# Other positions for the relu pairs and for the turned context block in a hand-scheduled attention ring

## The chip, the cores and the metric

The kernel runs on one core of one Trainium2 chip. The metric is the device time of one execution in microseconds (us); a profile of one execution shows every engine's instructions with their start times.

## The reference

One block of a network over 4096 tokens with 256 features: linear attention (exp features) with a residual and a layernorm, then a transformer layer: layernorm, softmax attention with 16 heads of width 16 over all 4096 tokens, output projection, and a mixture of 8 experts of which each token uses 2, and a last layernorm. The part that matters here is the softmax attention:

```python
h = _layernorm(x, ln1_g, ln1_b)
q = (h @ Wq).reshape(Bb, Ss, H, Dh)          # H = 16, Dh = 16, Ss = 4096
k = (h @ Wk).reshape(Bb, Ss, H, Dh)
v = (h @ Wv).reshape(Bb, Ss, H, Dh)
scores = jnp.einsum('bqhd,bkhd->bhqk', q, k) / jnp.sqrt(jnp.float32(Dh))
attn = jax.nn.softmax(scores, axis=-1)
ctx = jnp.einsum('bhqk,bkhd->bqhd', attn, v).reshape(Bb, Ss, Dd)
```

## The kernel before

`program` runs stages one after the other: `linear_attention`, `softmax_attention`, `output_projection`, `routing`, `dispatch`, `experts`, `combine`. The change touches constants that only `softmax_attention` uses.

**The ring.** Work goes in 128 chunks (16 heads x 8 chunks of 512 queries). Keys are held in two sides of 2048, the first at partitions 0 and up, the second at 64 and up, so that two matmuls of 48 or 50 rows are issued as a pair. A chunk has 16 slots, t = 0 to 15, written out by hand. In slot t TensorE does, in this order:

- `scores(c, t)` (L661): two matmuls give the scores of 256 keys against 512 queries, into one of two halves of `s_ps`. It waits until the exp of slot t - 2 has read that half. ScalarE then takes one exp over 128 x 1024 (L742) into `probs`.
- `max_pair(c + 2, t)` (L653): two matmuls (k = 0 and 1, one for each side of the keys) give the scores again, with queries on the partitions, for the chunk two ahead. Each fills a block of `m_ps`, which has three banks: block b lies in bank b % 3. VectorE takes the maximum of each block into `unit_max` (L776). The maxima are needed as two extra rows of `q_stage` before that chunk's scores.
- a visit of `values` (L676) in the slots of `SLOTS` = 10 to 24, where 16 to 24 are slots 0 to 8 of the next chunk: `probs` times the values, accumulated in `o_ps`. Visit 0, in slot 10, is 512 queries wide, the others 256; slot 9 has none. A float32 matmul shows as two records, so a visit is 8.
- in slot `TURN_SLOT`, `turn_o` (L686): four small float32 matmuls turn the finished context `o_here` into block `TURN_BLOCK` of the same three banks. VectorE copies it out (`copy_ctx`, L784), after the pair of its slot.

**Blocks.** A chunk has 33 blocks (`RING_BLOCKS`): 32 of the pairs and one of the turn, so that bank numbers repeat in each chunk. `block_of` gives a pair's block: 2t + k, and one more for slots after `TURN_SLOT`. A matmul into block b waits until block b - 3 has been read. VectorE counts its reads, in order, in `m_read`.

**Relu pairs.** In slots of `RELU_PAIRS`, the k = 0 matmul uses `kd_ring`, which holds the difference of the keys of the two sides, so that its block is the difference of the two score blocks. ScalarE takes its relu into `excess` (L729, in `excess_pair`), ahead of the exp of the same slot. VectorE then makes one operation over the k = 1 block plus `excess` with the maximum (L770) instead of two maxima: max(a, b) = b + relu(a - b). The relu frees the k = 0 block by `excess_ready`; VectorE frees the k = 1 block, and adds 2 to `m_read`:

```python
past = [r for r in RELU_PAIRS if block_of(r, 0) in (b - 3, b - 3 + RING_BLOCKS)]
if past and c * RING_BLOCKS + b > 2:
    done = sum(r < t for r in RELU_PAIRS)
    pe.wait_ge(excess_ready, it * (PAIR * len(RELU_PAIRS)) + (c * len(RELU_PAIRS) + done))
elif c * RING_BLOCKS + b > 2:
    pe.wait_ge(m_read, it * (PAIR * RING_BLOCKS) + (c * RING_BLOCKS + b - 2))
```

VectorE's order in a chunk is pair 0, `tile_max` of the chunk before (L791, `FINISH_SLOTS` 0), pair 1, pair 2, the transpose of the split maxima (L794, `FINISH_SLOTS` 2), pair 3, and so on; the copy of the turned context stands behind the pair of `TURN_SLOT`. ScalarE's is (relu,) exp for each slot, with the copy of `o_ps` (L733) behind the exp of slot 8. SyncE sends the transposed maxima to `q_stage` in 16 small transfers (L528) and stores the context (L533, L535). The first two chunks' max pairs run alone, ahead of the ring, and the last two chunks of the ring have none beside them, so 126 chunks carry both.

Of the kernel before, what the change touches and what calls it, by code (L numbers as in the profile page):

```python
# [55 lines left out]

VISITS = ((0, 0, CHUNK),) + tuple((p, lo, lo + HALF) for p in range(1, UNITS // 2) for lo in (0, HALF))
SLOTS = tuple(range(10, 25))
COPY_SLOT, TURN_SLOT = 8, 10
RELU_PAIRS = (1, 3)  # L60
FINISH_SLOTS = (0, 2)
RING_BLOCKS = 2 * UNITS + 1
TURN_BLOCK = 2 * TURN_SLOT + 2
# [6 lines left out]
def block_of(t, k):  # L70
    return 2 * t + k + (1 if t > TURN_SLOT else 0)
# [384 lines left out]
def softmax_attention(nc, dram, keep):  # L456

    with ExitStack() as ctx:
# [171 lines left out]
        def _(pe):  # L630
# [8 lines left out]
            def max_pair(it, c, t):  # L639
# [4 lines left out]
                for k, at in enumerate((0, TOP_ROW)):  # L644
                    b = block_of(t, k)
# [6 lines that stand above are left out]
                    ring = kd_ring if k == 0 and t in RELU_PAIRS else k_ring  # L652
                    nc.tensor.matmul(m_ps[:, b % 3, :], q_stage[at:at + SROWS, col:col + P],  # L653
# [69 lines left out]
        def _(act):  # L723
            act.preload_act_table(ACT.Exp)

            def excess_pair(n, t):

                act.wait_ge(m_done, n * (2 * UNITS) + (2 * t + 1))
                nc.scalar.activation(excess[:, :], m_ps[:, block_of(t, 0) % 3, :], ACT.Relu).then_inc(excess_ready, 1)  # L729
# [5 lines left out]
            def chunk(i, ahead, first=False):  # L735
                for t in range(UNITS):
                    if ahead and t in RELU_PAIRS:
                        excess_pair(i + LEAD, t)
# [7 lines left out]
            for n in range(LEAD):  # L746
                for t in RELU_PAIRS:
                    excess_pair(n, t)
# [931 lines left out]
```

## Time and profile before

| | us |
|---|---|
| three runs | 3922.61, 3912.91, 3909.77 |
| median | 3912.91 |
| the profiled execution | 3922.61 |
| its span, first to last instruction | 3920.8 |
| TensorE / VectorE / ScalarE / GpSimd busy in the span | 3528.2 / 2914.5 / 2613.0 / 696.1 |
| mean granted TensorE clock over the span | 0.937 |

The busy times are sums over stages with different limits. The max pairs run from 319.7 us to 3002 us of the span, so the ring is about two thirds of it.

### The profile page before, as it was taken

How to read it: one execution, taken by the hardware profiler on the slowest of the kernel's cores; microseconds unless marked ns; L12 is line 12 of the kernel's file. 1: busy time of each engine (PE TensorE's matmuls, PEld its weight loads, DVE VectorE, ACT ScalarE, POOL GpSimd, SP SyncE). 2: the span in 40 equal slices, each digit the busy share in tenths (PEclk: the TensorE clock that was granted, in tenths of full speed). 3: DMA queues.
4: the chain of work that ended last, by engine and by line, in shares of the span. 5: the costliest groups of instructions: out<-in, count | busy, mean ns of one | idle time of the engine just before them, and what ended most of it. 6: DMA issues, size and time to landing. Idle time of an engine off the chain costs nothing. (4 is left out here: it accounts for less than half of the span.)

```text
span 3920.8 us, 87382 instructions
## 1 busy us (share of the span) xinstructions
PE 3528.2 (90%) x29108; PEld 1918.7 (49%) x29108; DVE 2914.5 (74%) x5522; ACT 2613.0 (67%) x3037; POOL 696.1 (18%) x703
## 2 busy tenths in 40 slices
PE   8477999999999999999999999999999706999990
PEld 4243444444444444444444444444444605999980
DVE  1636999999999999999999999999996522333335
ACT  2132888888888888888888888888888103555540
POOL 0000000000000000000000000000000357888856
PEclk8595999999999999999999999999999757999995
DMA  3242010101101011010101101011000623444424
GB/s 95 81 161 51 12 25 14 24 13 26 24 13 26 13 24 25 13 24 13 26 16 21 26 12 25 14 24 25 14 12 7 204 102 126 146 136 138 142 83 133
DMA packets 158897, 206.66 MB, mean 53 GB/s; under 512 B 50064, under 2 KB 123664, under 8 KB 153232
## 3 DMA queue, kind: packets, MB, share of 16 engines
q1 hardware_dynamic: 140128, 173.78, 16.5%
q0 software_dynamic: 6336, 16.79, 1.4%
q10 hardware_dynamic: 12144, 12.06, 0.9%
q8 instruction: 202, 3.31, 0.4%
q14 instruction: 87, 0.71, 0.1%
HBM read 134.59 MB, written 66.85 MB: 51 GB/s over the span
## 5 line engine op out<-in xcount | busy, mean ns | idle before, releaser
L742 ACT ACTIVATE probs<-s_ps 128x1024 f32<-128x1024 f32 x2048 | 2056.1, 1026 | 408.6 <-PE s_ps L661 380.2
L776 DVE TENSOR_REDUCE unit_max<-m_ps 128x1 f32<-128x512 f32 x3584 | 2250.1, 686 | 57.1 <-PE m_ps L653 56.9
L676 PE MATMUL o_ps<-probs,v_here 128*32 128x256 f32 (+1 forms) x15360 | 1282.8, 406 | 0.5 <-ACT probs L742 0.5
L661 PE MATMUL s_ps<-q_stage,k_ring 50*128 50x512 f32 x4096 | 1024.4, 493 | 0.5
L653 PE MATMUL m_ps<-k_ring,q_stage 48*128 48x512 f32 x3840 | 963.6, 421 | 46.8 <-DMA q_stage<-qs_dram 25.9
L661 PEld LDWEIGHTS s_ps<-q_stage,k_ring 50*128 50x128 f32 x4096 | 384.2, 184 | 765.1 <-issue 646.2
L653 PEld LDWEIGHTS m_ps<-k_ring,q_stage 48*128 48x128 f32 x3840 | 619.9, 187 | 163.6 <-DVE unit_max L776 134.1
L676 PEld LDWEIGHTS o_ps<-probs,v_here 128*32 128x32 f32 x15360 | 303.2, 108 | 505.7 <-issue 502.7
L597 POOL TENSOR_TENSOR neg_max<-no_max,tile_max 128x4 f32<-128x4 f32 x127 | 25.3, 199 | 2447.9 <-DVE tile_max L791 2447.9
L1509 DVE TENSOR_TENSOR hidden_low<-h_ps,hidden_high 128x512 fp32r<-128x512 f32 x184 | 127.3, 692 | 366.4 <-ACT hidden_high L1473 366.4
L1469 ACT ACTIVATE h_ps<-h_ps,b_here 128x512 f32<-128x512 f32 x184 | 121.4, 660 | 255.4 <-PE h_ps L1406 255.4
L770 DVE CUSTOM_DVE_ANT_0 excess<-m_ps,excess 128x512 f32<-128x512 f32 x256 | 177.1, 692 | 151.2 <-ACT excess L729 150.8
L729 ACT ACTIVATE excess<-m_ps 128x512 f32<-128x512 f32 x256 | 153.0, 598 | 95.3 <-PE m_ps L653 88.1
L1418 PE MATMUL y_ps<-w_low,hidden_high 128*128 128x256 f32 x736 | 208.8, 284 | 0.0
L1418 PE MATMUL y_ps<-w_high,hidden_high 128*128 128x256 f32 x736 | 207.3, 282 | 0.0
L1418 PE MATMUL y_ps<-w_high,hidden_low 128*128 128x256 f32 x736 | 206.2, 280 | 0.0
L1406 PE MATMUL h_ps<-m_high,w_high 128*128 128x512 f32 x368 | 150.4, 409 | 4.3 <-issue 4.1
L1406 PE MATMUL h_ps<-m_high,w_low 128*128 128x512 f32 x368 | 145.8, 396 | 0.0
L1406 PE MATMUL h_ps<-m_low,w_high 128*128 128x512 f32 x368 | 145.2, 395 | 0.0
L1365 POOL TENSOR_TENSOR w_high<-w_in,zero 128x1024 fp32r<-128x1024 f32 x44 | 130.0, 2975 | 69.3 <-PEq L1437 61.5
L1418 PEld LDWEIGHTS y_ps<-w_high,hidden_high 128*128 128x128 f32 x736 | 138.0, 188 | 7.9
L1418 PEld LDWEIGHTS y_ps<-w_low,hidden_high 128*128 128x128 f32 x736 | 138.1, 188 | 7.4
(184 smaller groups left out, 2433.2 us busy)
## 6 DMA issues: line engine op xcount, KB each, us to landing
w_in<-in_W SPq DMA_DIRECT2D x46, 1024.0 KB, 4.9
q_stage<-max_turned SPq DMA_DIRECT2D x2048, 0.5 KB
q_stage<-qs_dram SPq DMA_DIRECT2D x768, 32.0 KB, 1.9
k_ring<-ks_dram SPq DMA_DIRECT2D x96, 128.0 KB, 4.3
slots_dram<-zero_rows SPq DMA_DIRECT2D x24, 512.0 KB, 6.7
rows_e<-slots_dram SPq DMA_DIRECT2D x24, 512.0 KB, 3.9
y_slots_dram<-y_out ACTq DMA_DIRECT2D x23, 512.0 KB, 4.3
qs_dram<-parts SPq DMA_DIRECT2D x16, 512.0 KB, 2.7
```

The lines of the kernel that those rows point to most:

```text
L653: nc.tensor.matmul(m_ps[:, b % 3, :], q_stage[at:at + SROWS, col:col + P], ring[at:at + SROWS, par, key:key + CHUNK], start=True, stop=Tru ...
L661: last = nc.tensor.matmul(s_ps[:, t % 2, k, :], k_ring[at:at + AROWS, par, P * t:P * t + P], q_stage[at:at + AROWS, buf * CHUNK:buf * CHUN ...
L676: last = nc.tensor.matmul(o_ps[at:at + SQ, lo:hi], v_here[:, par, first_tile(t) + 2 * k, :], probs[:, t, k, lo:hi], start=(pair == 0), sto ...
L729: nc.scalar.activation(excess[:, :], m_ps[:, block_of(t, 0) % 3, :], ACT.Relu).then_inc(excess_ready, 1)
L742: nc.scalar.activation(probs[:, t, :, :], s_ps[:, t % 2, :, :], ACT.Exp).then_inc(exp_done, 1)
L770: nc.vector.tensor_tensor_reduce(excess[:, :], m_ps[:, block_of(t, 1) % 3, :], excess[:, :], 1.0, LEAST, ALU.add, ALU.max, unit_max[:, b, ...
L776: nc.vector.tensor_reduce(unit_max[:, b, qt, 2 * j + k:2 * j + k + 1], m_ps[:, block_of(t, k) % 3, :], AX.X, ALU.max).then_inc(m_read, 1 + ...
L1365: nc.gpsimd.tensor_tensor(w1_high[:, b, half, :, :], w1[:, half, :, :], zero[:, :].unsqueeze(2).to_broadcast([P, FT, P]), ALU.add).then_in ...
L1406: last = nc.tensor.matmul(h_ps[:, f % 2, :], w[:, b, half, f, :], m[:, b, half, :], start=(half == 0 and n == 0), stop=(half == HALVES - 1 ...
L1418: last = nc.tensor.matmul(y_ps[:, b, t // 2, D * (t % 2):D * (t % 2) + D], h[:, f % 4, cols], w[:, b, f, :], start=(f == 0 and n == 0 and ...
L1469: nc.scalar.activation(h_ps[:, f % 2, :], h_ps[:, f % 2, :], ACT.Gelu_apprx_tanh, bias=b1_here[:, b, f:f + 1]).then_inc(h_read, 1)
L1509: nc.vector.tensor_tensor(hidden_low[:, f % 4, :], h_ps[:, f % 2, :], hidden_high[:, f % 4, :].bitcast(F32), ALU.subtract).then_inc(low_do ...
```

## The change

Two lines of constants. The pairs that go by way of ScalarE's relu are those of slots 2, 5, 11 and 14 instead of 1 and 3, and the context is turned in slot 11 instead of 10. `block_of`, `TURN_BLOCK` and all waits follow from these: the turned block is now block 24, between those of pair 11 (22 and 23) and of pair 12 (25 and 26), where it was 22, between pair 10 (20 and 21) and pair 11 (23 and 24).

```diff
 SLOTS = tuple(range(10, 25))
-COPY_SLOT, TURN_SLOT = 8, 10
-RELU_PAIRS = (1, 3)
+COPY_SLOT, TURN_SLOT = 8, 11
+RELU_PAIRS = (2, 5, 11, 14)
 FINISH_SLOTS = (0, 2)
 RING_BLOCKS = 2 * UNITS + 1
 TURN_BLOCK = 2 * TURN_SLOT + 2
```

## Rows read from the trace of the kernel before

**Rows 1.** Busy time by stretch: the pairs ahead of the ring, one whole chunk.

```profile
core 0: us, PE busy (x) PEld busy (x) DVE busy (x) ACT busy (x) POOL busy (x), PEclk, DMA share, GB/s
320.00:369.00 49.00, 46.41 (x99) 23.52 (x97) 44.85 (x83) 11.08 (x14) 1.10 (x6) 0.50 0.02 5
1494.95:1515.89 20.94, 20.80 (x198) 9.50 (x194) 19.36 (x36) 17.39 (x20) 0.55 (x3) 1.00 0.06 13
```

**Rows 2.** Groups by line: count, busy us, mean ns, idle before and its releasers.

```profile
L776 DVE TENSOR_REDUCE unit_max<-m_ps 128x1 f32<-128x512 f32 x3584 | 2250.1, 686 | 57.1 <-PE m_ps L653 56.9
L742 ACT ACTIVATE probs<-s_ps 128x1024 f32<-128x1024 f32 x2048 | 2056.1, 1026 | 408.6 <-PE s_ps L661 380.2
...
L653 PEld LDWEIGHTS m_ps<-k_ring,q_stage 48*128 48x128 f32 x3840 | 619.9, 187 | 163.6 <-DVE unit_max L776 134.1 <-issue 26.7 <-DVE unit_max L770 1.3
...
L770 DVE CUSTOM_DVE_ANT_0 excess<-m_ps,excess 128x512 f32<-128x512 f32 x256 | 177.1, 692 | 151.2 <-ACT excess L729 150.8 <-PE m_ps L653 0.4
```

**Rows 3.** Weight loads, slots 4 and 5: start, length, [idle before <-what ended it].

```profile
1500.18 0.19 PEld L661 LDWEIGHTS s_ps<-q_stage,k_ring 50*128 50x128 f32 x2 [0.41 <-issue]
1500.29 0.19 PEld L653 LDWEIGHTS m_ps<-k_ring,q_stage 48*128 48x128 f32 x2
...
1501.41 0.19 PEld L661 LDWEIGHTS s_ps<-q_stage,k_ring 50*128 50x128 f32 x2 [0.41 <-ACT probs L742]
```

**Rows 4.** Weight loads of slots 1 to 4, with the relu pairs 1 and 3.

```profile
1517.15 0.19 PEld L661 LDWEIGHTS s_ps<-q_stage,k_ring 50*128 50x128 f32 x2 [0.41 <-issue]
...
1518.39 0.18 PEld L661 LDWEIGHTS s_ps<-q_stage,k_ring 50*128 50x128 f32 x2 [0.41 <-issue]
...
1519.63 0.19 PEld L661 LDWEIGHTS s_ps<-q_stage,k_ring 50*128 50x128 f32 x2 [0.41 <-ACT probs L742]
...
1520.14 0.18 PEld L653 LDWEIGHTS m_ps<-k_ring,q_stage 48*128 48x128 f32 x1 [0.22 <-DVE unit_max L776]
...
1521.14 0.19 PEld L661 LDWEIGHTS s_ps<-q_stage,k_ring 50*128 50x128 f32 x2 [0.41 <-issue]
```

**Rows 5.** ScalarE and VectorE in the same slots.

```profile
1517.91 0.60 ACT L729 ACTIVATE excess<-m_ps 128x512 f32<-128x512 f32 x1 [0.38 <-PE m_ps L653]
1518.41 1.94 ACT L742 ACTIVATE probs<-s_ps 128x1024 f32<-128x1024 f32 x2
...
1517.26 0.68 DVE L776 TENSOR_REDUCE unit_max<-m_ps 128x1 f32<-128x512 f32 x1
1517.86 0.17 DVE L791 TENSOR_REDUCE tile_max<-unit_max 128x4 f32<-128x32 f32 x1
1518.78 0.69 DVE L770 CUSTOM_DVE_ANT_0 excess<-m_ps,excess 128x512 f32<-128x512 f32 x1 [0.75 <-ACT excess L729]
...
1519.40 1.28 DVE L776 TENSOR_REDUCE unit_max<-m_ps 128x1 f32<-128x512 f32 x2
1520.60 0.23 DVE L794 STREAM_TRANSPOSE max_turned<-max_parts 128x64 f32<-128x64 f32 x1
1521.27 0.69 DVE L770 CUSTOM_DVE_ANT_0 excess<-m_ps,excess 128x512 f32<-128x512 f32 x1 [0.44 <-ACT excess L729]
```

**Rows 6.** Weight loads of slots 9 to 11, with the wide visit and the turn.

```profile
1506.45 0.19 PEld L661 LDWEIGHTS s_ps<-q_stage,k_ring 50*128 50x128 f32 x2 [0.41 <-issue]
...
1506.90 0.19 PEld L661 LDWEIGHTS s_ps<-q_stage,k_ring 50*128 50x128 f32 x2
...
1507.96 0.18 PEld L653 LDWEIGHTS m_ps<-k_ring,q_stage 48*128 48x128 f32 x1 [0.46 <-DVE unit_max L776]
...
1509.28 0.13 PEld L686 LDWEIGHTS m_ps<-o_here,gather 128*32 128x32 f32 x4 [0.30 <-issue]
1509.61 0.19 PEld L661 LDWEIGHTS s_ps<-q_stage,k_ring 50*128 50x128 f32 x2 [0.20 <-issue]
```

**Rows 7.** VectorE from slot 11 on: the copy of the turned block, pairs 11 to 0.

```profile
1509.85 0.29 DVE L784 TENSOR_SCALAR ctx_stage<-m_ps 128x128 f32<-128x128 f32 x1
1510.38 7.56 DVE L776 TENSOR_REDUCE unit_max<-m_ps 128x1 f32<-128x512 f32 x12 [0.25 <-PE m_ps L653]
```

## The prediction, made before the changed kernel was run

> **What bounds the kernel now.** First the busy shares by stretch [rows 1]. In one chunk of the ring, 20.94 us, TensorE is busy for 20.80, VectorE for 19.36, ScalarE for 17.39, at the full clock (1.00, which is 2.4 GHz). No engine has much room by that view, and TensorE's busy time is modelled, so it doesn't say who sets the pace. Then the groups by line [rows 2]: TensorE's loads for the max matmuls sat idle for 134.1 us until VectorE had read a block, and VectorE sat idle for 150.8 us until a relu of ScalarE was done, over 256 of them: 0.59 us each. So VectorE waits at each relu pair, and TensorE waits for VectorE. Then the order of time, slot by slot. I write S(t) for the time at which slot t loads the weights of its scores.
>
> An ordinary slot whose second max load isn't held takes 1.23 us: 1500.18 to 1501.41, with the two max loads together from 1500.29 [rows 3]. Slot 9, without a visit, takes 0.45 (1506.45 to 1506.90); slot 10, with the wide visit and the turn, takes 2.71 (1506.90 to 1509.61), and its second max load stands until 1507.96 for VectorE [rows 6]. Slot 3, 1519.63 to 1521.14, takes 1.51, its second max load held until 1520.14 [rows 4]. From these rows come the terms:
>
> - a held slot: the next slot starts 1.00 after the second max load (1520.14 to 1521.14) [rows 4]; this passes 1.23 when the load is over 0.24 behind S.
> - slot 10: the next slot starts 1.65 after that load (1507.96 to 1509.61) [rows 6]. The turn's last loads start 0.33 ahead of the end. About 0.11 of that also stands between an ordinary visit and the next scores, so I give the turn 0.22 (bounds 0.11 and 0.33).
> - VectorE: twelve maxima in 7.56 us, or 0.61 to 0.63 from one to the next [rows 7]; one takes 0.69 to free its block [rows 2], and the load that waits comes 0.05 later. Where VectorE has caught up, the first maximum of a slot starts at S + 0.77 (1509.61 to 1510.38) [rows 6, 7].
> - a relu pair: relu at S + 0.76 (1517.15 to 1517.91) for 0.60; VectorE's operation at S + 1.63 (1518.78), so 0.27 behind the relu's end; VectorE's next one 0.62 later (1519.40) [rows 4, 5].
>
> The last point decides. An ordinary pair leaves VectorE free at S + 2.0 (0.77 + two times 0.61); a relu pair, where VectorE has nothing else to do meanwhile, at S + 2.25. It saves VectorE an operation and makes it later. The maximum of slot r + 1 then ends at S(r) + 2.95, and the second max load of slot r + 2, whose bank it frees, goes at S(r) + 3.0, though slot r + 2 starts at S(r) + 2.47: a load 0.5 behind, and 0.28 us lost. Slot 3 shows just that behind relu pair 1. Pair 3 costs next to nothing in the same terms, since slot 3 is already long while its relu isn't late. Run through all 16 slots with these terms, the old order gives 20.97 us a chunk; the row says 20.94.
>
> **The change, slot by slot.** Nothing else moves: same matmuls, same exps. ScalarE gets two more relus a chunk, at 0.5 us from one start to the next (1517.91 to 1518.41) [rows 5], 17.4 + 1.0 to 1.2 of 22: it has room, and the exp behind a relu ends at S + 2.29 (0.76 + 0.50 + 1.03), ahead of slot t + 2 at S + 2.47. VectorE loses two maxima (2 x 0.61) and gains two waits of about 0.59. I set S(14) = 0 and go on with the terms above:
>
> - 14 (relu), 1.28; 15, 1.24: S(0) = 2.51. VectorE's operation starts at 1.64, the maxima of slot 15 at 2.26 and 2.87, the first one ends at 2.95.
> - 0: its second load goes at 3.0, 0.48 behind: 1.48. S(1) = 3.99.
> - 1, 1.24: S(2) = 5.22. Here `tile_max` has lost its cover. Before, it ran in the wait for relu 1 (1517.86, the operation at 1518.78) [rows 5]; now pair 1 follows at once. It takes 0.17; I add 0.09 to 0.10, as operations overlap by about 0.08 (0.69 long, 0.61 apart), with 0 and 0.22 as bounds. Pair 1 starts at 4.82 and ends at 5.51.
> - 2 (relu): load at 5.56, 0.33 behind: 1.33. S(3) = 6.55. Operation at 6.87.
> - 3, 1.24: S(4) = 7.79. The transpose is uncovered too: it stood in the wait for relu 3 (1520.60 to 1521.27) [rows 5], now between relu pair 2 and pair 3. It takes 0.23; I add 0.16 (bounds 0 and 0.28). Pair 3's first maximum ends at 8.35.
> - 4: load at 8.40, 0.61 behind: 1.61. S(5) = 9.39.
> - 5 (relu), 1.24; 6, 1.24: S(7) = 11.87. Operation at 11.03, maximum of 6 ends at 12.34.
> - 7: 0.52 behind: 1.52. 8, 1.24; 9, 0.45: S(10) = 15.07.
> - 10: its second load waits for the first maximum of slot 9, which waits for slot 9's own matmul (S(9) + 0.77). So it goes 1.06 behind, as before, however early VectorE is free. Without the turn: 1.06 + 1.65 - 0.22 = 2.49. S(11) = 17.55.
> - 11 (relu), with the turn: 1.23 + 0.22 = 1.46. S(12) = 19.01.
> - 12: here the turned block shifts the numbers. For other relu pairs the second load of the next slot waits for the relu (b - 3 is its block). Behind pair 11 it is block 26, and 26 - 3 = 23 is VectorE's block of the relu pair, freed at S(11) + 1.64 + 0.70; the load goes at S(11) + 2.39, 0.93 behind its slot: 1.93. S(13) = 20.94. The copy of the turned block (0.29) comes right behind it, and the maximum of slot 12 ends 0.15 ahead of need.
> - 13, 1.24: S(14) = 22.18.
>
> The chunk grows from 20.97 to 22.18 in the same terms, by 1.21, or by 1.24 against the row; I take 1.22. By slot, in the same terms: 0 +0.20, 2 +0.10, 3 -0.29, 4 +0.38, 7 +0.28, 12 +0.64, the rest -0.10. Times the 126 chunks with max pairs beside them: 154 us. The two chunks of max pairs ahead of the ring are VectorE's (busy 44.85 of 49.00) [rows 1]; there a relu can run while VectorE is behind, and two more pairs save up to 0.3 each, 1 us in all. Sum: +153 us.
>
> SyncE stays hidden: the 16 transfers of maxima start 0.3 us later in a chunk that is 1.2 longer. The store starts about 3 us later in its chunk, with its few transfers still ahead of the next.
>
> The balance of ScalarE and VectorE is where I weigh a rule. The trace has VectorE at 92% of a chunk and ScalarE at 83% [rows 1]. The Trainium skill, Perfetto Trace Analysis, sections Identifying the Most-Contended Engine and Optimizing Scalar/DVE Operations, would have one work on the engine with the highest occupancy, and says that offloading from a saturated VectorE to ScalarE may make sense. By that this change gains, which is the first rival below. That VectorE's waits at relu pairs are 0.59 us each [rows 2] speaks against it here: VectorE is full with small waits in it, not saturated with a queue of ready work.
>
> **The rivals.**
>
> Faster: VectorE is the bound and gives back what is taken from it. Two operations less are 1.22 us a chunk, which would be 19.7, and TensorE's own slots leave room for it (14 at 1.23, slot 3 among them, 0.45 for slot 9, and 0.24 + 1.65 for slot 10: 19.6). That is -154 us, 3759. It needs the relu to be done when VectorE gets there: VectorE would have to come to slots 2, 5, 11 and 14 at S + 1.6, and in slots 11 to 15 it takes its first maximum at S + 0.77 [rows 6, 7], so it is 0.9 us too early. From that point on each relu pair is a gain; below it a loss. For it speaks only the occupancy.
>
> No change: VectorE sets the pace, but two maxima less (-1.22) are eaten by two more waits (+1.18): -0.04 a chunk, -5 us, 3908. For it: VectorE's busy time and relu waits together fill 20.5 of 20.94. Against it: the replay puts each loss at a place of TensorE's, and waits at the new places are not shorter.
>
> Slower, by less: the shift of blocks behind the turn costs no more than another relu pair does, 0.28 in place of 0.70 at slot 12. Then +0.8 a chunk, +101 us, 4014. Or the late slots 4 and 7 (0.38 and 0.29) are taken up by the wait in slot 10: +0.55, +70, 3983. Against the second: that wait starts from S(9).
>
> Slower, by more: an exp behind a relu comes so late that scores wait too, in slots 0, 4, 7, which have 0.1 to 0.2 us to spare. At 0.2 a relu this is 0.8 a chunk, +250 in all, 4160.
>
> **How the numbers follow.** Against the profiled execution (3922.6, of it 3920.8 the span) the sum gives 4075.6; it lies 9.7 above the median of the three runs, so against the median it is 3912.9 + 153 = 4066. My own terms' bounds: `tile_max` at 0 or 0.22 gives -0.06 or +0.13, the transpose -0.16 or +0.12, the turn -0.11 or +0.11, together -0.33 or +0.36 a chunk, or -42 and +45 us: 4024 to 4111. Chances: the forecast 0.77, less slow 0.08 (both ways), slower by more 0.05, no change 0.05, faster 0.05. The range reaches down to the first of the less slow cases: 4010 to 4111. Within 0.3% (12 us) a measurement of this kernel hardly tells a change from none. Faster 0.05, same 0.05, slower 0.90.
>
> **What would show it.** In the changed profile a chunk takes 22.2 us. TensorE's second max load is held 0.5 behind its slot in slots 0, 4 and 7 (0.6 in 4) and 0.9 in slot 12, and no longer in slot 3; slot 10 takes 2.5 and slot 12 about 1.9. VectorE's operations of L770 are 512, each behind an idle wait of 0.4 to 0.7 for its relu, 300 us in all, and TensorE's idle time for VectorE on L653 about doubles. Idle time of ScalarE for scores hardly falls. I am wrong if the waits for relus nearly vanish (then VectorE was behind, and it is faster), if slots 0, 4 and 7 stay at 1.25, or if slot 12 takes no more than 1.5.

## The result and the profile after

The changed kernel takes 4078.5 us (median of 4 runs, 4068.6 to 4079.7), the kernel before 3915.2 us beside it (3909.8 to 3922.6). The ratio is 1.041, with a 95% interval of 1.0385 to 1.0435: slower by 163 us. Forecast were 4066 us and +153.

First the busy time by stretch, the pairs ahead of the ring and one whole chunk, which answers to [rows 1].

```profile
core 0: us, PE busy (x) PEld busy (x) DVE busy (x) ACT busy (x) POOL busy (x), PEclk, DMA share, GB/s
320.00:368.00 48.00, 45.98 (x97) 23.34 (x96) 42.62 (x83) 13.41 (x18) 1.10 (x6) 0.50 0.02 5
1500.00:1522.15 22.15, 21.79 (x196) 9.26 (x194) 17.87 (x36) 17.98 (x22) 0.55 (x3) 1.00 0.05 12
```

A chunk has grown from 20.94 to 22.15 us. VectorE has less to do in it (17.87 us against 19.36) and ScalarE a little more (17.98 against 17.39); the clock is the same. TensorE's busy time rises too, from 20.80 to 21.79, with the same matmuls; the ends of its instructions are modelled, so that isn't more work. The row alone leaves open where the 1.2 us went; the waits below show it. The groups by line, as in [rows 2]:

```profile
L742 ACT ACTIVATE probs<-s_ps 128x1024 f32<-128x1024 f32 x2048 | 1997.3, 1028 | 204.8 <-PE s_ps L661 204.5
...
L653 PEld LDWEIGHTS m_ps<-k_ring,q_stage 48*128 48x128 f32 x3584 | 568.9, 187 | 306.5 <-DVE unit_max L776 192.8 <-DVE unit_max L770 85.0 <-issue 26.5
...
L770 DVE CUSTOM_DVE_ANT_0 excess<-m_ps,excess 128x512 f32<-128x512 f32 x512 | 354.2, 692 | 490.9 <-ACT excess L729 489.6 <-PE m_ps L653 1.3
L729 ACT ACTIVATE excess<-m_ps 128x512 f32<-128x512 f32 x512 | 305.7, 597 | 381.8 <-PE m_ps L653 381.8
```

VectorE stands idle ahead of each of its 512 relu operations, 490 us in all where it was 151 for 256. TensorE's max loads stand for VectorE 278 us (192.8 + 85.0) where it was 135. The two places with the largest loss, seen in TensorE's weight loads, first slot 4 with the start of slot 5:

```profile
1562.93 0.19 PEld L661 LDWEIGHTS s_ps<-q_stage,k_ring 50*128 50x128 f32 x2 [0.41 <-ACT probs L742]
1563.04 0.19 PEld L653 LDWEIGHTS m_ps<-k_ring,q_stage 48*128 48x128 f32 x1
1563.54 0.18 PEld L653 LDWEIGHTS m_ps<-k_ring,q_stage 48*128 48x128 f32 x1 [0.32 <-DVE unit_max L776]
...
1564.53 0.18 PEld L661 LDWEIGHTS s_ps<-q_stage,k_ring 50*128 50x128 f32 x2 [0.41 <-issue]
```

Then slots 11 to 13, where slot 11 now holds the turn and a relu pair:

```profile
1572.71 0.19 PEld L661 LDWEIGHTS s_ps<-q_stage,k_ring 50*128 50x128 f32 x2 [0.84 <-ACT probs L742]
...
1574.17 0.19 PEld L661 LDWEIGHTS s_ps<-q_stage,k_ring 50*128 50x128 f32 x2 [0.20 <-issue]
1574.28 0.19 PEld L653 LDWEIGHTS m_ps<-k_ring,q_stage 48*128 48x128 f32 x1
1575.11 0.18 PEld L653 LDWEIGHTS m_ps<-k_ring,q_stage 48*128 48x128 f32 x1 [0.65 <-DVE unit_max L770]
...
1576.10 0.19 PEld L661 LDWEIGHTS s_ps<-q_stage,k_ring 50*128 50x128 f32 x2 [0.41 <-ACT probs L742]
```

And VectorE in the same chunk, around `tile_max` and the transpose (slots 1 to 3), and around the turned block (slots 11 to 13), which answer to [rows 5, 7]:

```profile
1559.83 0.18 DVE L791 TENSOR_REDUCE tile_max<-unit_max 128x4 f32<-128x32 f32 x1
1559.95 1.29 DVE L776 TENSOR_REDUCE unit_max<-m_ps 128x1 f32<-128x512 f32 x2
1562.06 0.69 DVE L770 CUSTOM_DVE_ANT_0 excess<-m_ps,excess 128x512 f32<-128x512 f32 x1 [0.81 <-ACT excess L729]
...
1562.67 0.24 DVE L794 STREAM_TRANSPOSE max_turned<-max_parts 128x64 f32<-128x64 f32 x1
1562.84 1.85 DVE L776 TENSOR_REDUCE unit_max<-m_ps 128x1 f32<-128x512 f32 x3
...
1574.36 0.69 DVE L770 CUSTOM_DVE_ANT_0 excess<-m_ps,excess 128x512 f32<-128x512 f32 x1 [1.33 <-ACT excess L729]
...
1574.97 0.28 DVE L784 TENSOR_SCALAR ctx_stage<-m_ps 128x128 f32<-128x128 f32 x1
1575.18 1.28 DVE L776 TENSOR_REDUCE unit_max<-m_ps 128x1 f32<-128x512 f32 x2
```

ScalarE in slot 11:

```profile
1573.49 0.60 ACT L729 ACTIVATE excess<-m_ps 128x512 f32<-128x512 f32 x1 [0.99 <-PE m_ps L653]
1573.98 1.94 ACT L742 ACTIVATE probs<-s_ps 128x1024 f32<-128x1024 f32 x2
```

In slot 4 the second max load goes 0.61 us behind the scores (1562.93 to 1563.54) and the slot takes 1.60. In slot 12 it goes 0.94 behind (1574.17 to 1575.11), released by the relu operation of slot 11 (L770), and the slot takes 1.93. That relu ends at 1574.09 and VectorE starts at 1574.36, 0.27 behind, as before the change. The operations that used to lie in a wait now stand in VectorE's way: 0.12 us for `tile_max` (1559.83 to 1559.95) and 0.17 for the transpose (1562.67 to 1562.84).

Slot by slot, from the start times of the score loads in the trace, means over 113 chunks in the middle of the ring (us):

| slot | before | after, forecast | after, measured |
|---|---|---|---|
| 0 | 1.27 | 1.48 | 1.48 |
| 2 | 1.24 | 1.33 | 1.27 |
| 3 | 1.51 | 1.24 | 1.24 |
| 4 | 1.23 | 1.61 | 1.62 |
| 7 | 1.27 | 1.52 | 1.52 |
| 10 | 2.70 | 2.49 | 2.48 |
| 11 | 1.24 | 1.46 | 1.45 |
| 12 | 1.27 | 1.93 | 1.94 |
| all 16 | 20.94 | 22.18 | 22.15 |

Where the rest is. From the first score load of the ring to the end of the experts' matmuls the two profiled executions differ by 151 us, which is the ring. The spans differ by 158.1 (4078.9 and 3920.8): ahead of the ring the changed kernel is 1 us shorter, and behind the last matmul, in `combine`, which the change doesn't touch, it takes 108.5 us against 100.6. These lines of the waits of that stage are not there before:

```profile
POOL gathered L1551 <- DVE sum_here L1589: 9.2, 1, 9.2
DVE std_n L1600 <- remote: 5.2, 1, 5.2
DVE mean_var_n L1598 <- remote: 3.5, 1, 3.5
DVE stats_here_n L1595 <- remote: 3.2, 1, 3.2
```

VectorE stood ahead of three operations for something that this profile doesn't show ("remote"), 11.9 us in all, and GpSimd then stood once for 9.2 us until VectorE had added a chunk's rows. In the profiles of all nine experiments below, the same stretch takes 100.3 to 101.5 us, with the same code. So these 8 us belong to the execution that was profiled; why they arose is open. Nor is it shown that the other runs at 4078 to 4080 us have them and the one at 4068.6 doesn't, since one execution was profiled. A second part varies too: the first chunk of the ring took 27.03 us before and 27.38 after, both at a granted clock of 0.50, but 23.92 at a mean of 0.63 in the experiment with filled waits below, and 23.0 to 28.0 over all experiments. Differences of a few us between medians are better read from the chunk times.

### The profile page after: what moved, and what is told of

The parts are those of the page before. It is cut to its first block and busy times, and to the rows that moved or that the text cites. A ratio compares the mean times of both kernels' runs of the same rounds, so it can differ in the third digit from the quotient of the medians.

```text
span 4078.9 us, 88141 instructions
## 1 busy us (share of the span) xinstructions
PE 3651.7 (90%) x29108; PEld 1882.1 (46%) x29108; DVE 2718.8 (67%) x5522; ACT 2680.2 (66%) x3293; POOL 696.5 (17%) x703
## 5 line engine op out<-in xcount | busy, mean ns | idle before, releaser
L742 ACT ACTIVATE probs<-s_ps 128x1024 f32<-128x1024 f32 x2048 | 1997.3, 1028 | 204.8 <-PE s_ps L661 204.5
L776 DVE TENSOR_REDUCE unit_max<-m_ps 128x1 f32<-128x512 f32 x3072 | 1917.4, 681 | 79.8 <-PE m_ps L653 75.8
L653 PE MATMUL m_ps<-k_ring,q_stage 48*128 48x512 f32 x3584 | 1106.5, 428 | 71.7 <-DVE unit_max L770 26.2
L653 PEld LDWEIGHTS m_ps<-k_ring,q_stage 48*128 48x128 f32 x3584 | 568.9, 187 | 306.5 <-DVE unit_max L776 192.8
L770 DVE CUSTOM_DVE_ANT_0 excess<-m_ps,excess 128x512 f32<-128x512 f32 x512 | 354.2, 692 | 490.9 <-ACT excess L729 489.6
L729 ACT ACTIVATE excess<-m_ps 128x512 f32<-128x512 f32 x512 | 305.7, 597 | 381.8 <-PE m_ps L653 381.8
L653 PE MATMUL m_ps<-kd_ring,q_stage 48*128 48x512 f32 x512 | 206.5, 403 | 0.2
```

What stands on the lines that cost most here:

```text
L742: nc.scalar.activation(probs[:, t, :, :], s_ps[:, t % 2, :, :], ACT.Exp).then_inc(exp_done, 1)
L770: nc.vector.tensor_tensor_reduce(excess[:, :], m_ps[:, block_of(t, 1) % 3, :], excess[:, :], 1.0, LEAST, ALU.add, ALU.max, unit_max[:, b, ...
L776: nc.vector.tensor_reduce(unit_max[:, b, qt, 2 * j + k:2 * j + k + 1], m_ps[:, block_of(t, k) % 3, :], AX.X, ALU.max).then_inc(m_read, 1 + ...
```

## The experiments

All are compared with the kernel before in the same session. The chunk times are means over 113 chunks, taken as above.

**The turn alone.**

```diff
-COPY_SLOT, TURN_SLOT = 8, 10
+COPY_SLOT, TURN_SLOT = 8, 11
 RELU_PAIRS = (1, 3)
```

> The kernel before with the turn alone moved to slot 11 (relu pairs stay 1 and 3). Theory (VectorE's late reads hold TensorE's second max load; behind the turned block that load waits for VectorE's read of the k = 1 block): slot 10 2.48 us, slot 11 1.45, the second load of slot 12 about 0.65 behind its slot instead of 0.28, slot 12 about 1.65, so +0.37 us a chunk and +46 us in all (1.012). Rival (the shift of blocks is harmless without a relu pair in front of it, and the 0.66 us lost in slot 12 of the changed kernel are the relu's): slot 12 stays at 1.27, +0, ratio 1.000.

Measured: 3966.8 against 3918.4 us, ratio 1.0116 (1.0094 to 1.0139), +48 us; a chunk 21.33, +0.38. Weight loads of slot 12:

```profile
1527.24 0.19 PEld L661 LDWEIGHTS s_ps<-q_stage,k_ring 50*128 50x128 f32 x2 [0.20 <-issue]
...
1527.90 0.18 PEld L653 LDWEIGHTS m_ps<-k_ring,q_stage 48*128 48x128 f32 x1 [0.36 <-DVE unit_max L776]
...
1528.90 0.19 PEld L661 LDWEIGHTS s_ps<-q_stage,k_ring 50*128 50x128 f32 x2 [0.41 <-ACT probs L742]
```

The load is held 0.66 with no relu pair near. Turned in slot 11, the block costs 0.38 in the slot behind it. Turned in slot 10, which is long, it costs the slot behind it nothing (slot 11 takes 1.24 before). Other places weren't tried.

**The relu pairs alone.**

```diff
 COPY_SLOT, TURN_SLOT = 8, 10
-RELU_PAIRS = (1, 3)
+RELU_PAIRS = (2, 5, 11, 14)
```

> The relu pairs of the change (2, 5, 11, 14) alone, the turn stays in slot 10. Theory: slot 12 is free (its second load waits for the relu, 1.24 us), relu pair 11 now costs in slot 13 (1.53), slots 0, 4 and 7 as in the changed kernel (1.48, 1.61, 1.52): 21.7 us a chunk, +0.76 against before, +96 us (1.025). With the turn's +46 that leaves some 15 us for which both are needed. Rival (the loss goes by the number of relu waits on VectorE, not by place): the same as the changed kernel, +155 us. Rival (occupancy of VectorE is what counts): no slower than before.

Measured: 4023.3 us, ratio 1.0248 (1.0224 to 1.0273), +105 us; a chunk 21.73, +0.79. Slots 13 and 14:

```profile
1555.23 0.19 PEld L661 LDWEIGHTS s_ps<-q_stage,k_ring 50*128 50x128 f32 x2 [0.41 <-ACT probs L742]
...
1555.76 0.18 PEld L653 LDWEIGHTS m_ps<-k_ring,q_stage 48*128 48x128 f32 x1 [0.23 <-DVE unit_max L776]
...
1556.76 0.19 PEld L661 LDWEIGHTS s_ps<-q_stage,k_ring 50*128 50x128 f32 x2 [0.41 <-issue]
```

Slot 12 takes 1.24, and slot 13, two behind pair 11, takes 1.52, as do slots 0 and 7. The two halves add up to +1.17 a chunk, and both together give +1.21.

**No relu pairs.**

```diff
-RELU_PAIRS = (1, 3)
+RELU_PAIRS = ()
```

> The kernel before without relu pairs: all 32 blocks of a chunk are read by VectorE's own maxima, ScalarE takes no relu. VectorE has 2 operations more, about 20.3 us of work a chunk. Theory: slot 3's 0.28 us loss goes; the transpose, no longer in the shadow of a wait, costs some 0.1 to 0.14 in slot 4, tile_max some 0.03: 20.8 us a chunk, -0.13 (between -0.08 and -0.25), -16 us (0.996). Rival (VectorE at 92 per cent is the bound and the relu pairs relieve it): two maxima more are +1.2 us a chunk, +150 us (1.04); if they only trade with waits, +0.

Measured: 3899.2 us (6 runs, 3897.3 to 3902.1), ratio 0.9942 (0.9926 to 0.9959), -19 us; a chunk 20.78. One chunk of it:

```profile
1479.99:1500.77 20.78, 20.62 (x200) 9.67 (x192) 20.37 (x36) 16.68 (x18) 0.55 (x3) 1.00 0.05 13
```

And its maxima and max loads by line:

```profile
L776 DVE TENSOR_REDUCE unit_max<-m_ps 128x1 f32<-128x512 f32 x4096 | 2559.9, 684 | 55.1 <-PE m_ps L653 52.9
...
L653 PEld LDWEIGHTS m_ps<-k_ring,q_stage 48*128 48x128 f32 x4096 | 684.4, 187 | 144.5 <-DVE unit_max L776 114.3 <-issue 26.2
```

VectorE is busy for 20.37 of 20.78 us, 98%, and the kernel is faster than with VectorE at 92% (before) or 81% (after). Slot 3 takes 1.24, 0.27 less than before; slots 2 and 4, behind `tile_max` and the transpose, take 1.29 and 1.31 (1.24 and 1.23 before). VectorE's first maximum starts 0.77 to 0.85 behind its scores in each slot but slot 10, so VectorE, full as it is, keeps up with TensorE. This kernel beats both.

**Four relu pairs, two slots apart.**

```diff
-RELU_PAIRS = (1, 3)
+RELU_PAIRS = (1, 3, 5, 7)
```

> Four relu pairs as in the change, but two slots apart (1, 3, 5, 7), turn in slot 10. Theory: a relu pair two slots behind another falls into the slot that is already long and costs next to nothing, so pairs 1 and 5 cost (slots 3 and 7 at about 1.5) and pairs 3 and 7 don't: +0.22 us a chunk, +28 us (1.007), though VectorE's idle waits for relus are as many as in the changed kernel. Rival (each wait costs): four losses of 0.28, +0.8 us a chunk, about +100 us, as with relu pairs 2, 5, 11, 14 and the turn in slot 10.

Measured: 3945.2 us, ratio 1.0058 (1.0035 to 1.0081), +27 us; a chunk 21.14, with slots 3 and 7 at 1.51 and 1.48. As many pairs a chunk as with the relu pairs alone, and a quarter of that loss. Against the kernel with none, since the kernel before already pays for its two, it is 0.36 us a chunk against 0.95:

```profile
L770 DVE CUSTOM_DVE_ANT_0 excess<-m_ps,excess 128x512 f32<-128x512 f32 x512 | 354.3, 692 | 334.2 <-ACT excess L729 333.7 <-PE m_ps L653 0.4
```

**More work for VectorE inside the waits**, in the changed kernel. The added operation computes nothing that is used. (Here and in the next diff the two tiles and the memset that it needs are left out.)

```diff
                 if t in RELU_PAIRS:
+                    nc.vector.tensor_reduce(filled[:, t:t + 1], filler[:, :], AX.X, ALU.max)
                     dve.wait_ge(excess_ready, n * len(RELU_PAIRS) + (RELU_PAIRS.index(t) + 1))
```

> The changed kernel with an idle operation of VectorE (a maximum over 128x256 of its own tile, some 0.33 us) ahead of the wait of each relu pair, 4 a chunk: 1.3 us a chunk more work for VectorE, which computes nothing that is used. Theory (VectorE stands idle there, for 0.6 to 0.9 us, until ScalarE's relu): it fits into the wait, +0 (within 0.3 per cent) against the changed kernel, 1.041 against before. Rival (VectorE's amount of work sets the pace): +1.3 us a chunk, +165 us, 1.083 against before.

Measured: 4068.2 us, ratio 1.0381 (1.0364 to 1.0399); a chunk 22.15, as in the changed kernel. VectorE in slot 11 (line numbers are 2 to 4 higher in this kernel):

```profile
1501.38 0.41 DVE L770 TENSOR_REDUCE filled<-filler 128x1 f32<-128x256 f32 x1
1502.79 0.69 DVE L774 CUSTOM_DVE_ANT_0 excess<-m_ps,excess 128x512 f32<-128x512 f32 x1 [1.00 <-ACT excess L731]
```

And the group of all its relu operations:

```profile
L774 DVE CUSTOM_DVE_ANT_0 excess<-m_ps,excess 128x512 f32<-128x512 f32 x512 | 354.3, 692 | 324.2 <-ACT excess L731 323.9
```

512 operations of 0.41 us more on VectorE, each starting some 0.08 ahead of the end of the one before it, and its idle time for relus falls from 490 to 324 us, 0.33 for each: the work lies in the wait whole. Its median is 10 us below the changed kernel's. Of the 12.6 us between the two profiles, 8.1 lie in `combine` and 3.5 in the first chunk of the ring, both told above.

**The same work in ordinary slots** of the kernel before (5, 7, 12 and 14).

```diff
+                if t in (5, 7, 12, 14):
+                    nc.vector.tensor_reduce(filled[:, t:t + 1], filler[:, :], AX.X, ALU.max)
                 for k in range(2):
                     dve.wait_ge(m_done, n * (2 * UNITS) + (2 * t + k + 1))
```

> The kernel before with the same idle operation of VectorE ahead of the pairs of slots 5, 7, 12 and 14, which are ordinary ones. Theory (VectorE takes each block as it comes and has no room there: a read that starts 0.3 late holds the second max load of the next slot): slots 6, 8, 13 and 15 grow from 1.24 to 1.27 to about 1.55, +1.16 us a chunk, +146 us, 1.037. Rival (TensorE has slack that takes up a delay of VectorE outside relu pairs): +0.

Measured: 4042.9 us, ratio 1.0308 (1.0287 to 1.0329), +125 us; a chunk 21.88, +0.94. Slots 6 and 13 take 1.52, slots 8 and 15 take 1.48. The size was overstated by a fifth. Slots 6 and 13 grew by 0.28 and slots 8 and 15, whose delay comes two slots behind another, by 0.24, where 0.29 was expected for each; and slots 0, 7 and 14 shrank by 0.03 to 0.04 each.

**One relu pair, in slot 5.**

```diff
-RELU_PAIRS = (1, 3)
+RELU_PAIRS = (5,)
```

> One relu pair alone, in slot 5, turn in slot 10. Theory, against the kernel without relu pairs (3899 us, 20.78 us a chunk): slot 7 goes from 1.24 to about 1.51, slots 6 and 8 lose 0.03 each by an earlier load: +0.22 us a chunk, +27 us, 3926; against before 1.002 (between 1.000 and 1.004). Rival (a relu pair relieves VectorE and the loss in the change comes from crowding four of them into a chunk): 3899 or less, 0.994 against before.

Measured: 3926.3 us (10 runs, 3922.9 to 3947.0), ratio 1.0028 (1.0015 to 1.0042); a chunk 21.02, slot 7 at 1.52. Weight loads of slot 7:

```profile
1522.01 0.19 PEld L661 LDWEIGHTS s_ps<-q_stage,k_ring 50*128 50x128 f32 x2 [0.41 <-ACT probs L742]
...
1522.53 0.18 PEld L653 LDWEIGHTS m_ps<-k_ring,q_stage 48*128 48x128 f32 x1 [0.23 <-DVE unit_max L776]
...
1523.53 0.19 PEld L661 LDWEIGHTS s_ps<-q_stage,k_ring 50*128 50x128 f32 x2 [0.41 <-issue]
```

Against the kernel with none this is +0.23 us a chunk, +27 us in the medians, for one pair; there is no crowding in it. Slot 7 grew by 0.28, no other slot by more than 0.03.

**VectorE's wait for the relu moved to the last place**, in the changed kernel. Behind it stood the wait for the block and a count of `dve_passed`, a semaphore that nothing waits for; both now stand ahead of it.

```diff
-                    dve.wait_ge(excess_ready, n * len(RELU_PAIRS) + (RELU_PAIRS.index(t) + 1))
                     dve.wait_ge(m_done, n * (2 * UNITS) + (2 * t + 2))
                     dve.sem_inc(dve_passed, 1)
+                    dve.wait_ge(excess_ready, n * len(RELU_PAIRS) + (RELU_PAIRS.index(t) + 1))
```

> The changed kernel with VectorE's two waits of a relu pair in the other order: first for the k = 1 block, which has long been there, then for the relu. Of the 0.87 us from the relu's start to VectorE's operation 0.27 lie behind the relu's end. Theory, if these 0.27 are the second wait and what stands behind it: VectorE starts 0.05 to 0.1 behind the relu, slots 0, 4, 7 and 12 shrink by 0.15 to 0.21 each, -0.72 us a chunk, -90 us against the changed kernel, 1.018 against before. Rival (the 0.27 are the way from ScalarE to this operation of VectorE, whatever the order): +0 against the changed kernel, 1.041.

Measured: 4011.0 us, ratio 1.023 (1.0212 to 1.0248), 67 us under the changed kernel; a chunk 21.63. ScalarE and VectorE in slot 2:

```profile
1537.80 0.60 ACT L729 ACTIVATE excess<-m_ps 128x512 f32<-128x512 f32 x1 [0.45 <-PE m_ps L653]
...
1538.54 0.69 DVE L770 CUSTOM_DVE_ANT_0 excess<-m_ps,excess 128x512 f32<-128x512 f32 x1 [0.70 <-ACT excess L729]
```

VectorE starts 0.74 behind the relu's start where it was 0.87, so 0.14 behind its end instead of 0.27. Half of the gap was what stood between the wait for the relu and the operation; whether the other wait or the count took it, this run doesn't tell. Neither theory had the size. Slots 0, 4, 7 and 12 are shorter by 0.13 to 0.14 each and the chunk by 0.52: where the operation behind the relu starts 0.13 earlier, the chunk gives back 0.13, one for one.

**One relu pair, in slot 10.**

```diff
-RELU_PAIRS = (1, 3)
+RELU_PAIRS = (10,)
```

> One relu pair alone, in slot 10, turn in slot 10. Slot 10 takes 2.7 us, held by the read of slot 9's block, and VectorE waits behind it for the turn. Theory (a relu pair costs by what is queued behind it): its late operation ends ahead of what slot 11 needs, so it costs nothing: 20.8 us a chunk, the time of the kernel without relu pairs, 3899 us, 0.994 against before, and 27 us less than with the one pair in slot 5. Rival (each relu pair costs its wait, wherever it stands): 3926, 1.002.

Measured: 3897.0 us (5 runs), ratio 0.9954 (0.9941 to 0.9968) against 3915.1; a chunk 20.78, as without relu pairs, each slot within 0.01. VectorE in slot 10 and behind:

```profile
1497.04 0.69 DVE L770 CUSTOM_DVE_ANT_0 excess<-m_ps,excess 128x512 f32<-128x512 f32 x1 [0.49 <-ACT excess L729]
...
1497.88 0.29 DVE L784 TENSOR_SCALAR ctx_stage<-m_ps 128x128 f32<-128x128 f32 x1
1498.42 1.93 DVE L776 TENSOR_REDUCE unit_max<-m_ps 128x1 f32<-128x512 f32 x3 [0.25 <-PE m_ps L653]
```

VectorE waits 0.49 for the relu here too, and it costs nothing, since it waits again for TensorE ahead of slot 11 (0.25).

## Why the prediction was right, and where it wasn't

- That a relu pair makes VectorE later where it has caught up, and that slot r + 2 pays for it: shown. One pair alone costs 0.23 us a chunk in slot 5 and nothing in slot 10. The wait filled with work costs nothing, the same work outside a wait costs, and a shorter wait pays back in full.
- That two pairs two slots apart cost about as one: shown by the pairs 1, 3, 5, 7, which cost 0.36 us a chunk against the kernel with none, 0.18 for two.
- That the shift of blocks behind the turned block makes slot 12 wait for VectorE: shown twice, by the turn alone (0.66 behind) and by the relu pairs alone (slot 12 free, slot 13 long).
- Slot 10: its second load is held as before (1.06 us), however early VectorE is. As forecast.
- The uncovered operations: the transpose takes 0.17 (forecast 0.16). `tile_max` takes 0.12 (forecast 0.09 to 0.10), but it costs nothing: the four maxima ahead of it come 0.60 apart, not 0.61 to 0.62, so it starts earlier than I had it, and pair 1 starts 0.77 behind its scores, as soon as TensorE lets it. Slot 2 is 1.27, not 1.33. That is the only slot off by more than 0.02.
- The sum: 22.15 us a chunk for 22.18, or 151 us for 154 in the ring. The pairs ahead of the ring gave back 0.1 us, not 1. Against the medians the change costs 163. In the profiles 8 us of the rest are in `combine` and in no step of mine.
- Wrong: the size of VectorE's waits. I took the mean of before, 0.59, for the new ones, and gave 300 us in all. They are 0.96 each, 490 us. My own terms held the answer: where VectorE has caught up, S + 0.77 to S + 1.63 is 0.86. Before, `tile_max` and the transpose filled part of the two waits; in slot 11 it is 1.33. The sum of slots didn't use this number, but the no-change rival did: its balance (-1.22 + 1.18) should have been -1.22 + 2.65 (490 - 151 over 128 chunks), and it would have forecast a loss too.
- Wrong: that ScalarE's idle time for scores hardly falls. It fell from 380 to 205 us, and its idle time for relu inputs rose from 88 to 382. ScalarE takes the relu ahead of the exp of the same slot (1573.49 and 1573.98), so that by then the scores are there. Its busy time in a chunk grew by 0.6 us, where I had 1.0 to 1.2.
- The rival of exps so late that scores wait: it didn't happen, though not by much. In slots 0, 4 and 7 the scores go 0.23, 0.22 and 0.19 us behind the end of the exp that they wait for, and no score load goes less than 0.05 behind one (slot 10, before and after alike). Four relus a chunk in slots 1, 3, 5 and 7 cost far less, so the number of relus isn't the cause either.
- The faster rival: refuted here. With none of the maxima offloaded VectorE is at 98% of a chunk, and no kernel here has a shorter chunk than its 20.78 us; the one with a pair in slot 10 takes as long. The Trainium skill, Perfetto Trace Analysis, sections Identifying the Most-Contended Engine and Optimizing Scalar/DVE Operations, would have one work on the engine with the highest occupancy and says that offloading from a saturated VectorE may make sense. The runs here differ from that, and the measurement decides: with VectorE at 92% of a chunk, two more maxima taken from it, the turn left where it was, gave a chunk 0.79 us longer, and two given back to it a chunk 0.16 us shorter.

## What to carry to other kernels

An operation split over two engines saves work on the one and adds a handover. If the engine relieved is already waiting for its producer at that place, the handover makes it later: look at the start of its first instruction against the producer's, not at its busy share. When buffers go round a short ring, write down which read each load waits for; a delay then shows one ring's length later, and an extra block in the ring changes which engine the next load waits for. Delays cost least where a slot is already long for another reason.

## What was not expected of the hardware

What stands between the wait that ends last and the VectorE operation matters though the semaphores are the same: with another wait and a semaphore count behind it, the operation starts 0.27 us behind the relu's end, with nothing behind it 0.14. What makes up the 0.14 wasn't tried. And `combine` took 8 us more in one profiled execution (108.5 us against 100.3 to 101.5 in the ten others), in code that is the same in all of these kernels.
